# Layer 0 of a four-layer transformer: an earlier signal for the identity, a shorter lead of the spreading products, and rotation pieces spread over eight pairs

### Which function is being tuned?

```python
xn = _layernorm(x, axis=-1)
# attention
q, k, v = proj(wq), proj(wk), proj(wv)          # 512 -> 32 heads of 16
q = _apply_rope(q, sin, cos)                    # x * cos + rot * sin
k = _apply_rope(k, sin, cos)
...
# feed-forward, INTER = 1376
w = (qw[:, None, :] >> shifts[None, :, None] & MAXQ).reshape(-1, qweight.shape[1])
...
W = (w.astype(scales.dtype) - z[g_idx].astype(scales.dtype)) * s      # s = scales[g_idx]
h = jax.nn.silu(xf @ Wg) * (xf @ Wu)
out = h @ Wd
```

### What was edited?

In layer 0 alone. (1) The small columns of the constants are loaded right behind the identity, ahead of x, and the table of shifts gets a signal of its own, which VectorE awaits only before the first dequantization. (2) TensorE makes the spreading products of chunk i+2 ahead of chunk i, where it was i+3; VectorE and ScalarE keep their lead of three. (3) Pieces 6 to 15 are rotated in eight pairs (two in each of pairs 0 and 1, then one in each of pairs 2 to 7) where it was two in each of pairs 0 to 4; the add of a piece moves to the next pair, its high part to the pair two later, its low part two or three later, its store four later.

```diff
@@ -287,6 +287,7 @@
         phase = ctx.enter_context(nc.semaphore("phase"))
         x_in = [sig(f"x{half}_in", "sp") for half in range(NH)]
         rope_in = sig("rope_in", "sp")
+        shift_in = sig("shift_in", "sp")
         cst_in = sig("cst_in", "sp")
         tables_in = sig("tables_in", "act")
         scales_in = sig("scales_in", "act")
@@ -557,12 +558,11 @@
                 into.count += 16
 
             get(cst_in, cst[:, 0:C_COS0], t["cst"][:, 0:C_COS0])
+            get(cst_in, cst[:, C_IDX:C_WIDTH], t["cst"][:, C_IDX:C_WIDTH])
             for half in range(NH):
                 tiles = slice(4 * half, 4 * half + 4)
                 get(x_in[half], x_open[:, tiles, :], x_rows[:, tiles, :])
-                if half == 0:
-                    get(cst_in, cst[:, C_IDX:C_WIDTH], t["cst"][:, C_IDX:C_WIDTH])
-            get(cst_in, shift[:, :], t["shift"])
+            get(shift_in, shift[:, :], t["shift"])
 
         def sp_rope_tables(sp):
             sp.dma_start(cst[:, C_COS0:C_IDX], t["cst"][:, C_COS0:C_IDX]).then_inc(rope_in.sem, 16)
@@ -998,7 +998,8 @@
                     pe.wait_ge(out_read.sem, s.behind.out0 + len(PIECES) - 2 * (1 - j))
                 pe_chunk(pe, s, i, j, [P] * KT, xn, acc[j % 2], norm=s.norm if j == 0 and not first else None)
 
-            up_rounds(pe, s, lambda i, j, ft: pe_up_ahead(pe, s, i, j, ft), work, opening, first=first)
+            up_rounds(pe, s, lambda i, j, ft: pe_up_ahead(pe, s, i, j, ft), work, opening, lead=LEAD - 1 if s.behind else LEAD,
+                      first=first)
 
         def act_gate(act, s, half):
             nc.scalar.activation(s.sg[:, half, :], acc[0][half][:, :], ACT.Silu).then_inc(gate_read.sem, 1)
@@ -1127,8 +1128,9 @@
                 if j % 2 == 0:
                     return
                 if pair and 0 <= ft - X_TILE < 2 * QC:
-                    done = max(n for n, piece in enumerate(PIECES) if piece[0] == ft - X_TILE)
-                    pool.wait_ge(q_split[0].sem, in0.q0[0] + done // 2 + 1)
+                    for n, piece in enumerate(PIECES):
+                        if piece[0] == ft - X_TILE:
+                            pool.wait_ge(q_split[n % 2].sem, in0.q0[n % 2] + n // 2 + 1)
                 for half in range(NH):
                     pool.wait_ge(h_hi_done.sem, s.hhi0 + 2 * ft + half + 1)
                     pool_h(pool, s, ft, half)
@@ -1634,7 +1636,6 @@
             piece(13)
             pe_up_ahead(pe, up, 1, 1, 0)
             piece(14)
-            pe_up_ahead(pe, up, 2, 2, 1)
             piece(15)
 
         def act_piece(act, s, n):
@@ -1697,9 +1698,7 @@
             act_piece_high(act, s, 1)
             for n in range(9, 12):
                 act_piece(act, s, n)
-            act_piece_high(act, s, 2)
             act_piece(act, s, 12)
-            act_piece_high(act, s, 3)
             act_piece(act, s, 13)
             act_hi(act, up, 0, 0, ALL)
             act_piece(act, s, 14)
@@ -1707,28 +1706,34 @@
             act_piece(act, s, 15)
             act_hi(act, up, 2, 2, ALL)
 
-        def dve_pieces(dve, s, pieces):
-
-            def of(n):
-                tile, half = PIECES[n]
-                return heads0.tiles[tile][2][:, at(half)], rot0[:, n % 2, :]
+        def piece_parts(n):
+            tile, half = PIECES[n]
+            return heads0.tiles[tile][2][:, at(half)], rot0[:, n % 2, :]
+
+        def dve_rotate(dve, s, pieces):
 
             for n in pieces:
-                v, rot = of(n)
+                v, rot = piece_parts(n)
                 dve.wait_ge(out_read.sem, s.out0 + n + 1)
                 if n >= 2:
                     dve.wait_ge(step_d.sem, s.d0 + n - 1)
                 nc.vector.stream_shuffle(rot, v, [q ^ HD // 2 for q in range(32)]).then_inc(step_a.sem, 1)
             for n in pieces:
-                v, rot = of(n)
+                v, rot = piece_parts(n)
                 dve.wait_ge(step_a.sem, s.a0 + n + 1)
                 nc.vector.tensor_tensor(seqs(rot), seqs(rot), bcast(cst[:, C_SIN0:C_SIN0 + SEQ], 2), ALU.mult)\
                   .then_inc(step_b.sem, 1)
+
+        def dve_add(dve, s, pieces):
             for n in pieces:
-                v, rot = of(n)
+                v, rot = piece_parts(n)
                 dve.wait_ge(step_b.sem, s.b0 + n + 1)
                 dve.wait_ge(step_c.sem, s.c0 + n + 1)
                 nc.vector.tensor_tensor(v, v, rot, ALU.add).then_inc(step_d.sem, 1)
+
+        def dve_pieces(dve, s, pieces):
+            dve_rotate(dve, s, pieces)
+            dve_add(dve, s, pieces)
 
         def pool_piece(pool, s, n):
 
@@ -1766,8 +1771,8 @@
             dve_pieces(dve, s, (0, 1))
             low(7)
             dve_pieces(dve, s, (2, 3))
-            piece_low(dve, nc.vector, s, 0)
             dve_pieces(dve, s, (4, 5))
+            dve.wait_ge(shift_in.sem, shift_in.count)
             for j in range(LEAD):
                 dve_dequant(dve, up, j, j, ALL)
                 dve_lo(dve, up, j, j, ALL)
@@ -1784,28 +1789,32 @@
 
         N_PIECES = len(PIECES)
 
+        ROTATED = {-3: (0, 1), -2: (2, 3), -1: (4, 5), 0: (6, 7), 1: (8, 9), 2: (10,), 3: (11,), 4: (12,), 5: (13,), 6: (14,), 7: (15,)}
+
+        def rotated(ft, parity=None):
+
+            return [n for n in ROTATED.get(ft, ()) if parity is None or n % 2 == parity]
+
         def sp_pair(sp, s, ft):
-            for n in (2 * ft, 2 * ft + 1):
-                if n < N_PIECES:
-                    sp_piece(sp, s, n)
+            for n in rotated(ft - 4):
+                sp_piece(sp, s, n)
 
         def act_pair(act, s, ft):
-            for n in (2 * ft + 4, 2 * ft + 5):
-                if n < N_PIECES:
-                    act_piece_high(act, s, n)
+            for n in rotated(ft - 2):
+                act_piece_high(act, s, n)
 
         def dve_pair(dve, s, ft):
-            if 2 * ft + 7 < N_PIECES:
-                dve_pieces(dve, s, (2 * ft + 6, 2 * ft + 7))
-            if 2 * ft + 2 < N_PIECES:
-                piece_low(dve, nc.vector, s, 2 * ft + 2)
+            if ft:
+                dve_add(dve, s, rotated(ft - 1))
+            for n in rotated(ft - 3, 0):
+                piece_low(dve, nc.vector, s, n)
+            dve_rotate(dve, s, rotated(ft))
 
         def pool_pair(pool, s, ft):
-            for n in (2 * ft + 6, 2 * ft + 7):
-                if n < N_PIECES:
-                    pool_piece(pool, s, n)
-            if 2 * ft + 3 < N_PIECES:
-                piece_low(pool, nc.gpsimd, s, 2 * ft + 3)
+            for n in rotated(ft):
+                pool_piece(pool, s, n)
+            for n in rotated(ft - 2, 1):
+                piece_low(pool, nc.gpsimd, s, n)
 
         def plan_v0():
 
@@ -3025,6 +3034,7 @@
                 sp_in0_load(sp, in0, i)
             sp_up(sp, up0, True)
             sp_up(sp, up0, pair=lambda ft: sp_pair(sp, in0, ft))
+            sp_pair(sp, in0, up0.nf)
             sp_proj(sp, down0, True)
             sp_proj(sp, down0)
             sp_v0(sp, v0)
```

### Where does the old version spend its time?

The page is one execution under the profiler, slowest core; times in us unless marked ns, Lnnn a source line. Parts: engine busy times, 40 slices in busy tenths (PEclk is TensorE's granted clock), DMA queues, the critical chain, the costliest instruction groups (busy, mean ns, idle before and its releaser), DMA issues. The chain is left out here.

```text
span 2705.2 us, 41496 instructions
## 1 busy us (share of the span) xinstructions
PE 2527.0 (93%) x14976; PEld 2024.2 (75%) x14976; DVE 1482.5 (55%) x2196; ACT 1029.1 (38%) x2038; POOL 927.6 (34%) x581
## 2 busy tenths in 40 slices
PE   5988999899969999999999989999999999999898
PEld 4767777677756678778888868888888878877566
DVE  5884556532167652224444457888878872211574
ACT  3332145432045532213333344455444543213452
POOL 3342110234530133214444455555555544320000
PEclk8989999999989999999999999999999999999899
DMA  2231155931422211124444332222222201111420
GB/s 85 71 113 46 51 101 72 51 48 39 55 68 67 32 45 40 32 62 149 142 147 144 127 95 86 86 85 85 81 66 81 73 25 48 33 46 30 101 56 32
DMA packets 250045, 195.91 MB, mean 72 GB/s; under 512 B 108540, under 2 KB 190340, under 8 KB 249922
## 3 DMA queue, kind: packets, MB, share of 16 engines
q1 hardware_dynamic: 249664, 193.73, 29.2%
q10 hardware_dynamic: 258, 0.49, 0.1%
HBM read 129.43 MB, written 44.04 MB: 64 GB/s over the span
## 5 line engine op out<-in xcount | busy, mean ns | idle before, releaser
L531 PE MATMUL banks<-xn_hi,w_hi 128*128 128x512 f32 x1264 | 502.9, 398 | 7.7 <-ACT sgf L1004 4.5
L531 PE MATMUL banks<-xn_hi,w_lo 128*128 128x512 f32 x1264 | 495.7, 392 | 0.0
L531 PE MATMUL banks<-xn_lo,w_hi 128*128 128x512 f32 x1264 | 495.3, 392 | 0.0
L519 DVE TENSOR_TENSOR w_lo<-banks,w_hi 128x512 fp32r<-128x512 f32 (+4 forms) x164 | 100.7, 624 | 342.4 <-ACT w_hi L511 340.1
L531 PEld LDWEIGHTS banks<-xn_hi,w_hi 128*128 128x128 f32 x1264 | 239.3, 189 | 57.3 <-DVE w_lo L519 9.5
L531 PEld LDWEIGHTS banks<-xn_hi,w_lo 128*128 128x128 f32 x1264 | 239.2, 189 | 51.5
L531 PEld LDWEIGHTS banks<-xn_lo,w_hi 128*128 128x128 f32 x1264 | 239.5, 189 | 47.9
L1107 POOL TENSOR_TENSOR h_lo<-sgf,h_hi 128x512 fp32r<-128x512 f32 (+1 forms) x94 | 125.2, 1336 | 366.3 <-ACT h_hi L1007 366.3
L2853 POOL TENSOR_TENSOR qk_raw<-qk_raw,rms 128x1024 f32<-128x1024 f32 x64 | 158.6, 2479 | 268.7 <-DMA qk_raw<-qk_scratch 268.7
L2447 POOL TENSOR_TENSOR ssq<-ssq,sq 128x512 f32<-128x512 f32 x128 | 165.2, 1291 | 185.2 <-ACT sq L2418 185.2
L2435 DVE TENSOR_SCALAR raw<-banks,cols 128x512 f32<-128x512 f32 x128 | 103.7, 810 | 182.1 <-ACT sq L2418 182.1
(11 more groups left out here) (288 smaller groups left out, 5955.8 us busy)
## 6 DMA issues: line engine op xcount, KB each, us to landing
qk_scratch<-raw SPq DMA_DIRECT2D x64, 512.0 KB, 3.0
qk_raw<-qk_scratch SPq DMA_DIRECT2D x64, 512.0 KB, 3.8
nat<-in_L_ffn_w SPq DMA_DIRECT2D x60, 256.0 KB, 2.6
head_scratch<-stage SPq DMA_DIRECT2D x16, 512.0 KB, 3.6
st_qs<-st_hi SPq DMA_DIRECT2D x64, 128.0 KB, 2.6
nat<-in_L_attn_Wq SPq DMA_DIRECT2D x32, 256.0 KB, 3.2
nat<-in_L_attn_Wk SPq DMA_DIRECT2D x32, 256.0 KB, 3.3
nat<-in_L_attn_Wv SPq DMA_DIRECT2D x32, 256.0 KB, 3.4
```

The costliest lines, as they stand in the source:

```text
L519: ins = nc.vector.tensor_tensor(w_lo[r, j, c], src[r, c], w_hi[r, j, c].bitcast(F32), ALU.subtract)
L531: mm = nc.tensor.matmul(to[half][:, :], w[0:n, j, k * P:(k + 1) * P], r, start=first and k == 0 and x == 0, stop=last and k == len(rows) - ...
```

### What were the times without the change?

| what | before |
|---|---|
| median of 3 runs | 2707.34 us |
| profiled execution | 2707.28 us |
| span of its trace | 2705.2 us |
| TensorE (PE) busy | 2527.0 us, 93% |
| VectorE (DVE) busy | 1482.5 us, 55% |
| ScalarE (ACT) busy | 1029.1 us, 38% |
| GpSimd (POOL) busy | 927.6 us, 34% |
| mean granted TensorE clock | 0.973 |

### Faster or slower?

Run time stayed within half a per cent, down by 0.26%.

The change makes the kernel 0.26% faster: 2702.8 us (median of 9 runs, 2697.55 to 2704.57) against 2709.93 us (median of 9, 2703.58 to 2712.36) for the kernel before, a ratio of 0.9974 with a 95% interval of 0.9963 to 0.9985. That is 7 us, 4 to 10 by the interval, where 21 were forecast.

What follows compares the result with a forecast made beforehand. VectorE's queue was taken to bound layer 0's feed-forward: 24.5 us lost, less about 2 and 2, leaves 20 to 21, plus 1 at the start: 21 us off 2707.3, so 2686 us, 8 in 10 between 2680 and 2697.

Steps and rivals of the forecast that it cites:

- The limit: Layer 0's feed-forward: VectorE's queue, not TensorE, sets the pace; five pairs rotating two pieces lose about 24.5 us.
- The pairs with two pieces: Layer 0's feed-forward, pairs 0 and 1: TensorE is only just catching up, so they cost about 2 us.
- The price of a single piece: Layer 0's feed-forward, six single pairs: 11.4 to 12.2 us a pair, level with TensorE, costing about 2 us.
- The sum of both: Layer 0's feed-forward: about 2 us for pairs 0 and 1, about 2 more for six single pairs.
- The shorter lead of the spreading products: Layer 0's feed-forward: removes TensorE's 10.1 us wait on dequantized chunks, but alone only turns it into the silu wait.
- sentence on the slower side: Lead of two: each of eleven pairs waits another 1 us, lowered clock stays: 2714 us; chance of slower 0.03.
- The first chunk: Before layer 0's feed-forward: the shorter lead lets the last projection piece go before the first dequantized chunk; no separate size.
- The start: Kernel start: VectorE no longer waits for the table of shifts until 16.22 us; other holds leave 1 us gained.
- Adds put off: Layer 0's feed-forward: with one piece and the add put off, 11.4 to 12.2 us a pair; no separate size.

### Why the forecast had the right sign and three times the gain

The main cause of the measured outcome: rotating one piece a pair instead of two shortened VectorE's pairs from 16.6 to 12.7 us, and no further, and a pair that still rotated two pieces and added two took 17.0 us, because VectorE's operations run 1.4 to 3 times as long while GpSimd is at work. With GpSimd's operations in these pairs cut to 32 columns, which leaves out most of their results, the same kernel took 2687.13 us instead of 2702.8, and its pairs 11.85 us, TensorE's own pace. That is a ratio to before of 0.9911 (0.989 to 0.9932), 24 us, as much as the forecast counted as lost. The stretches kept back about 16 of them.

Point by point:

- The limit. The forecast said that VectorE's queue, not TensorE, sets the pace, and that five pairs with two pieces lose 24.5 us. Right: with GpSimd's operations cut, layer 0's value products (the first matmuls behind the feed-forward) started 24.3 us earlier than before.
- The pairs with two pieces. This is the step that failed. The forecast gave pairs 0 and 1 about 2 us over TensorE's pace, because TensorE would only just be catching up; no row gave that figure. Measured from one gated product (VectorE's product of the silu with the up chunk) to the next, they were 14.0, 17.0 and 14.1 us, 9.5 us over three times 11.85. The third of these spans rotates one piece, but it adds two. With the adds put off such a pair should have lost VectorE's wait of 1.25 us for GpSimd; it lost the wait and grew from 16.6 to 17.0 us. Before, GpSimd was done when VectorE came to the low part and the next unpacking, 0.68 and 0.47 us. With the adds moved ahead of them both ran beside GpSimd, 1.77 and 1.51 us, and the two products with sin took 3.07 us instead of 2.46; only the two adds became shorter, 2.39 instead of 3.38. With GpSimd's operations cut, the 17.0 us were 12.1.
- The price of a single piece, too low as well. The forecast split the 16.6 us of a pair into 7.7 us that stay and 8.9 us that belong to the pieces, halved the latter, and took off something for the add put off: 11.4 to 12.2 us, level with TensorE's 11.7. Measured: 12.7 us for four spans and 12.2 for one, together 3.8 us over five times 11.85, where about 2 were forecast. The 7.7 us did not stay: they hold two unpackings, and one of them went from 0.47 to 1.51 us. A single pair had 2.4 us of stretches (low part 1.1, unpacking 1.0, product with sin 0.3), a pair with two pieces 4.8; without them VectorE worked 10.3 us in a single pair, well under TensorE's pace.
- The sum of both. These eight spans made 108.0 us where TensorE needs 94.8: 13.2 us lost, where about 4 were forecast. With GpSimd's operations cut the same eight made 95.3 us. That difference of 9 us, and the lead's 2 to 4 us, is most of the 14 by which the forecast missed.
- The shorter lead of the spreading products. The forecast said that it would only turn one wait of TensorE into another. So it did (10.1 and 4.5 us became 7.7 us on silu alone), but it was not free: VectorE waited 2.73 us for the spreading product of chunk 4, which TensorE now makes only behind chunk 1. Put into the kernel before alone it cost 4 us (2714.06 us, ratio 1.0015, 1.0004 to 1.0027), and undoing it in the kernel after took the time from 2702.8 to 2698.41 us, 1.9 us by the start of the value products. The forecast had this mechanism in its sentence on the slower side, at 1 us for each of eleven pairs; it was 3 us, once, and the waits did not come back in the pairs where VectorE sets the pace.
- The first chunk. TensorE went from the last projection piece on without a stop, as forecast (its wait of 1.21 us at 94.11 us is gone), but VectorE sets the pace behind it, so little of it is kept.
- The start. Forecast 1 us, measured 0.1: TensorE's transposes moved from 16.24 to 11.52 us, but GpSimd's sums wait behind a cast of scales that land at 18.6 us.
- Adds put off. With two pieces in each of pairs 0 to 4 and all else as after, the kernel took 2709.5 us (ratio 1.0005, 0.9991 to 1.0018). So the net gain hangs on spreading the pieces. Putting off the adds can have given 2 us at most: that is by how much this kernel reached layer 0's value products ahead of one that had only the shorter lead, and the early start is in it too.

The profiled executions have 9.7 us gained at the value products of layer 0 and 6.4 us in the span. The 3.3 us between lie in the attention of layer 2, which the change doesn't touch: from its first to its last exponential it took 611.4 us in the kernel before and 615.2 in the kernel after. The six profiled executions take between 608 and 616 us there; the three with the pieces spread took 615 to 616, the three with two pieces a pair 608 to 611. With one profiled execution of each kernel it stays open whether that is chance or follows from what went before. The timed 7 us (4 to 10) holds both numbers.

Why VectorE's operations stretch: the Trainium skill, "SBUF — State Buffer", section "Who interferes with whom", says that GpSimd's only pair of ports is VectorE's second one, and that "A DVE instruction with two SBUF inputs contends with a GpSimd instruction that reads SBUF", whoever comes second being blocked. The traces agree: the low part, with two inputs in SBUF, took 1794 ns beside GpSimd and 745 without; the subtraction with one input in PSUM took 688 ns either way; an add that began at 157.10 us, 0.3 us ahead of GpSimd's operation, took 0.68 us, and the low part that began behind it, at 157.70, 1.80 us. The same section counts a plain `tensor_scalar` among the operations that can take both ports; unpacking, which is one, took 1055 ns on average and 482 without GpSimd.

### What carries over to other kernels?

When an engine's queue is the limit and its work is moved or spread thinner, price each operation by what will run beside it in the new order, also those that are not moved: here an unpacking that was counted as fixed went from 0.47 to 1.51 us, and a pair whose wait of 1.25 us was taken away became 0.4 us longer. Before moving work in time between VectorE and GpSimd, look which instructions of the profile come in two durations, and what GpSimd does at the long ones. And a shorter lead on an engine that is not the limit can still delay the one that is: look who consumes what is now made later.

### What did the runs show of the hardware that was not expected?

- VectorE's operations take up to three times as long beside GpSimd. An unpacking of 128x512 took 0.48 us alone and 1.51 us when it began during an operation of GpSimd on 512 columns; a low part 0.68 to 0.75 us alone and 1.80 us so. GpSimd seems to be held up in turn, though its spans are rough: its low part of a piece took 1.30 us where VectorE stood idle (230.36 us in the kernel after) and 1.47 to 1.74 us earlier, within the pairs.
- Idle time of TensorE goes with a lower clock: between 120 and 160 us, where TensorE waited some us at a time, the granted clock was 0.84 to 0.96 in windows of 20 us, in all kernels but one. Before the waits, from 100 to 120 us, it was 1.00. In the kernel with GpSimd's operations cut TensorE hardly waited, and it was 1.00 throughout 100 to 220 us.
- The attention of layer 2 took between 608 and 616 us in six profiled executions, in kernels that are the same there. A gain of 7 us is seen more sharply in a landmark of the trace near the change than in the whole time.
